# Local-attention transformer layers on one core: probabilities turned by VectorE in 32x32 blocks, values in groups of 32 rows, scores from 64x32 tiles, inverse roots by ln and exp with one refinement

**Profiler page.** The page is one execution under the profiler, slowest core; times in us unless marked ns, Lnnn a source line. Parts: engine busy times, 40 slices in busy tenths (PEclk is TensorE's granted clock), DMA queues, the critical chain, the costliest instruction groups (busy, mean ns, idle before and its releaser), DMA issues. The chain is left out here.

```text
span 4254.8 us, 100818 instructions
## 1 busy us (share of the span) xinstructions
PE 3916.9 (92%) x39488; PEld 3135.9 (74%) x39488; DVE 3122.6 (73%) x7181; ACT 2713.9 (64%) x4894; POOL 2073.6 (49%) x1217
## 2 busy tenths in 40 slices
PE   3787778999999999999999999999999999999997
PEld 2555546877887777777777877778787777877774
DVE  5555538877777877787777777777787777777872
ACT  0343445767677776767677676767767676767763
POOL 1000006655555655555565555655555655556550
PEclk7788989999999999999999999999999999999998
DMA  3222210000000000000000000000000000000000
GB/s 110 73 63 76 68 35 11 1 2 2 7 7 7 11 2 2 12 2 16 2 2 7 7 2 16 2 1 12 2 17 2 2 6 7 2 7 2 2 2 21
DMA packets 70627, 66.46 MB, mean 16 GB/s; under 512 B 5374, under 2 KB 65020, under 8 KB 70140
## 3 DMA queue, kind: packets, MB, share of 16 engines
q1 hardware_dynamic: 70156, 60.00, 5.1%
HBM read 38.76 MB, written 21.23 MB: 14 GB/s over the span
## 5 line engine op out<-in xcount | busy, mean ns | idle before, releaser
L1261 POOL TENSOR_TENSOR rot_a<-rot_a,rot_b 128x1024 f32<-128x1024 f32 x384 | 907.9, 2364 | 315.2 <-DVE rot_b L1082 312.0
L1278 POOL TENSOR_TENSOR probs<-probs,rden 128x512 f32<-128x512 f32 x384 | 400.4, 1043 | 1185.1 <-DVE rden L1150 1185.1
L703 PE MATMUL psum<-wqk,xs 128*128 128x256 f32 x3072 | 748.1, 387 | 82.9 <-ACT xs L917 42.2
L788 PEld LDWEIGHTS psum<-z_t,m_of 128*128 128x128 f32 x6144 | 734.4, 192 | 115.9 <-issue 114.4
L970 ACT COPY z_t<-psum 128x512 f32<-128x512 f32 x768 | 412.3, 588 | 625.4 <-PE psum L770 625.4
L1082 DVE TENSOR_TENSOR rot_a<-psum,rotary_table 128x512 f32<-128x512 f32 x768 | 526.1, 685 | 353.3 <-ACT sq L933 346.8
L788 PE MATMUL psum<-z_t,m_of 128*128 128x128 f32 x6144 | 749.6, 275 | 0.0
L703 PEld LDWEIGHTS psum<-wqk,xs 128*128 128x128 f32 x3072 | 568.9, 192 | 233.8 <-issue 115.6
L1270 POOL TENSOR_TENSOR rot_a<-rot_a,rnorm 128x1024 f32<-128x1024 f32 x384 | 730.7, 1903 | 0.0
L933 ACT ACTIVATE sq<-psum 128x512 f32<-128x512 f32 x768 | 448.0, 599 | 282.2 <-PE psum L703 282.1
L719 PE MATMUL psum<-ident,rot_a 128*128 128x128 f32 x3072 | 483.9, 280 | 49.8 <-ACT windows L955 49.0
(11 more groups left out here) (131 smaller groups left out, 6026.6 us busy)
## 6 DMA issues: line engine op xcount, KB each, us to landing
att_scratch<-att_parts SPq DMA_DIRECT2D x48, 384.0 KB, 3.3
att_stacked<-att_scratch SPq DMA_DIRECT2D x32, 576.0 KB
wqk<-w_qkv SPq DMA_DIRECT2D x24, 256.0 KB, 3.4
wvt<-w_vt SPq DMA_DIRECT2D x6, 512.0 KB, 4.8
wo<-w_o SPq DMA_DIRECT2D x6, 512.0 KB, 5.9
out<-x_rows SPq DMA_DIRECT2D x8, 256.0 KB, 3.4
w<-w SPq DMA_DIRECT2D x6, 341.0 KB
w<-w SPq DMA_DIRECT2D x12, 64.0 KB
```

What stands on the lines that cost most here:

```text
L703: last = pe.matmul(psum[:, RAW_A + half, i * 2 * P:(i + 1) * 2 * P], xs[:, u.n % 2, PAD + t * P:PAD + (t + 1) * P], wqk[:, u.pair].rearran ...
L788: last = pe.matmul(psum[:, OUT, u.member * P:(u.member + 1) * P], m_of[:, u.layer % 2, h, GROUP * second + i, :], z_t[:, u.two, h, i, :], ...
L1261: pool.tensor_tensor(a, a, b[:, :, ::-1, :], ALU.add).then_inc(rotated, 1)
L1278: pool.tensor_tensor(p, p, rden[:, u.two, :].unsqueeze(2).broadcast_to([P, 8, GK]), ALU.mult) \
```

**Old kernel.**

| | before |
| --- | --- |
| median of 3 runs | 4244.15 us |
| the profiled execution | 4256.53 us |
| its span | 4254.8 us |
| busy in the span: TensorE (matmul) | 3916.9 us (92%) |
| VectorE | 3122.6 us (73%) |
| ScalarE | 2713.9 us (64%) |
| GpSimd | 2073.6 us (49%) |
| projections of the units, from the first to the last start | 625.6 to 4130.4 us |

**Computes.**

```python
def attn_layer(x, Wqkv, qs, ksc, Wo):       # x: (8, 512, 128), token-shifted
    q, k, v = split(x @ Wqkv)               # 16 heads x 64
    q = l2norm(q) * qs; k = l2norm(k) * ksc
    q = q * cos * scale + rotate_half(q) * sin * scale
    k = k * cos / scale + rotate_half(k) * sin / scale
    # per window of 32 rows: 64 keys, the previous window and its own
    sim = einsum('bhwie,bhwje->bhwij', q, k) * 8   # masked band
    out = einsum('bhwij,bhwje->bhwie', softmax(sim), v)
    return out @ Wo

def ffn_layer(x, g, bln, W1, b1, W2, b2):
    xn = (x - mean) / sqrt(var + 1e-5) * g + bln
    a, gate = split(xn @ W1 + b1)
    return a * gelu(gate) @ W2 + b2

for i in range(6):
    x = attn_layer(shift_tokens(x), ...) + x
    x = ffn_layer(shift_tokens(x), ...) + x
```

**Patch.** It does these things at once. The transposes of the probabilities go from TensorE and ScalarE to one 32x32 block transpose on VectorE, one slot later than the weighing; the weighing itself (add_up, invert_sums, weigh) moves into the slot of the scores. The scores, per window one matmul on 128 rows by 32 columns with two heads' zero-padded keys beside each other, become two on 64 rows by 32 columns, one per head, and the value products take 32 rows (one window's keys) at a time, in four row groups that write four banks. Four banks are shared: they hold turned q, turned k and the scores of two heads, and later in the same slot the value products. One transpose per unit replaces two to four of the overlapping windows. Norms: GpSimd adds the two halves of the squares, VectorE sums half as many, ScalarE seeds the inverse root by ln and exp, GpSimd refines it with one Newton step. Rotation moves one slot earlier, and VectorE's order changes.

```diff
-    TURN_LAG, SCORE_LAG, WEIGH_LAG, COPY_LAG, VALUE_LAG, OUT_LAG = 4, 5, 6, 7, 10, 11
-    KEYS_LAG, ADD_LAG, NORM_LAG, SCALE_LAG = 3, 1, 2, 3
+    TURN_LAG, SCORE_LAG, WEIGH_LAG, VALUE_LAG, OUT_LAG = 4, 5, 6, 10, 11
+    KEYS_LAG, ADD_LAG, NORM_LAG, SCALE_LAG = 5, 1, 2, 3
...
-    STEPS = NEWTON + 1
+    STEPS = 4
...
-        k_t = sb("k_t", [P, 2, 2, W + N])
+        k_t = sb("k_t", [P, 2, W + N])
...
-        probs_t = sb("probs_t", [P, 2, NW, GROUP, W])
...
-        z_t = sb("z_t", [P, 2, 2, GROUP, P])
+        probs_t = sb("probs_t", [P, 2, NT * 2, GROUP, 2, W])
+        rows_of = sb("rows_of", [P, 2, NT, 2, C])
+        z_t = sb("z_t", [P, 2, GROUP * 2, P])
...
-        RAW_A, RAW_B, TURN, SCORE, Z_A, Z_B, OUT, FFN = range(8)
+        RAW_A, RAW_B, OUT, FFN = 0, 1, 6, 7
+        SHARED = 2
+        Q_BANK, K_BANK, SCORE = SHARED, SHARED + 1, SHARED + 2
...
-                if half == 0 and u.g % 2 and u.g >= 3:
-                    pe.wait_ge(norm_step, STEPS * ((u.g - 1) // 2))
                 for i in range(2):
                     t = 2 * half + i
                     last = pe.matmul(psum[:, RAW_A + half, i * 2 * P:(i + 1) * 2 * P],
@@ -711,66 +709,66 @@
                     return
                 if j == 0:
                     pe.wait_ge(scaled, u.g + 1)
-                    pe.wait_ge(windows_ready, u.g + 1)
-                else:
-                    pe.wait_ge(q_ready, u.g + 1)
+                    need(pe, z_ready, u.g + TURN_LAG - VALUE_LAG)
+                    need(pe, rows_ready, u.g + TURN_LAG - KEYS_LAG)
+                    if u.g < VALUE_LAG:
+                        need(pe, k_ready, u.g)
                 src = rot_a[:, u.a_buf].rearrange("p (t a d) -> p t a d", t=NT, a=2)
...
-            def turn_windows(u):
-
-                if u is None:
-                    return
-                need(pe, k_ready, u.g)
-                first, count, keys = window_part(u)
-                for i in range(count):
-                    w0 = W * (first + i)
-                    last = pe.transpose(psum[:keys, TURN, i * P:(i + 1) * P], xs[:, u.n % 2, w0:w0 + keys], ident[:])
-                last.then_inc(windows_turned, 1)
+            def take_shared(s):
+
+                if s - TURN_LAG < 0 or s - VALUE_LAG >= TOTAL:
+                    return
+                if s - TURN_LAG < TOTAL:
+                    pe.wait_ge(k_ready, s - TURN_LAG + 1)
+                else:
+                    pe.wait_ge(z_ready, s - VALUE_LAG)
+                    pe.wait_ge(rows_ready, min(s - KEYS_LAG, TOTAL))
+
+            def turn_rows(u):
+
+                if u is None:
+                    return
+                t, own = u.pair // 2, u.pair % 2
+                first = PAD + t * P - (0 if own else W)
+                pe.transpose(psum[:, SHARED, N // 2:N // 2 + P], xs[:, u.n % 2, first:first + P], ident[:]) \
+                    .then_inc(rows_turned, 1)
             def scores(u):
                 if u is None:
                     return
                 pe.wait_ge(k_ready, u.g + 1)
-                need(pe, p_ready, u.g - 1)
-                pe.matmul(psum[:, SCORE, :], identb[:], mask[:], start=True, stop=True)
+                need(pe, z_ready, u.g + SCORE_LAG - VALUE_LAG)
+                if u.g < VALUE_LAG:
+                    need(pe, centred, u.g)
+                for h in range(2):
+                    pe.matmul(psum[:, SCORE + h, :NT * GK], identb[:], mask[:], start=True, stop=True)
                 for t in range(NT):
                     for w in range(4):
-                        q0 = t * P + w * W
-                        last = pe.matmul(psum[W * w:W * w + W, SCORE, t * P:(t + 1) * P],
-                                         q_t[:, u.two, q0:q0 + W], k_t[:, u.two, :, q0:q0 + GK],
-                                         start=False, stop=True, skip_group_check=True)
+                        for h in range(2):
+                            q0, rows = t * P + w * W, slice(DH * h, DH * h + DH)
+                            last = pe.matmul(psum[W * w:W * w + W, SCORE + h, t * GK:(t + 1) * GK],
+                                             q_t[rows, u.two, q0:q0 + W], k_t[rows, u.two, q0:q0 + GK],
+                                             start=False, stop=True, skip_group_check=True)
                 last.then_inc(scored, 1)
-            def turn_probs(u):
-
-                if u is None:
-                    return
-                pe.wait_ge(weighed, u.g + 1)
-                if u.g + 1 < TOTAL:
-                    pe.wait_ge(centred, u.g + 2)
-                else:
-                    pe.wait_ge(p_ready, u.g)
-                for t in range(NT):
-                    last = pe.transpose(psum[:, SCORE, t * P:(t + 1) * P], probs[:, u.four, t * P:(t + 1) * P], ident[:])
-                last.then_inc(p_turned, 1)
-
-            def values(u):
-
-                if u is None:
-                    return
-                pe.wait_ge(p_ready, GROUP * (u.group + 1))
-                need(pe, z_ready, u.g)
-                for w in range(4):
-                    for h in range(2):
-                        rows = slice(DH * h, DH * h + DH)
-                        last = pe.matmul(psum[:, Z_A + h, w * P:(w + 1) * P],
-                                         windows[rows, u.n % 2, 4 * u.member + w + 2 - 2 * h, :],
-                                         probs_t[rows, u.group % 2, 4 * u.member + w].rearrange("p a q -> p (a q)"),
-                                         start=True, stop=True)
+            def values(u, s):
+
+                if u is None:
+                    return
+                pe.wait_ge(p_turned, GROUP * (u.group + 1))
+                if s - SCORE_LAG < TOTAL:
+                    pe.wait_ge(centred, s - SCORE_LAG + 1)
+                for own in range(2):
+                    for w in range(4):
+                        rows = slice(W * w, W * w + W)
+                        last = pe.matmul(psum[:, SHARED + w, 0:N // 2], rows_of[rows, u.n % 2, u.member, own, :],
+                                         probs_t[rows, u.group % 2, 2 * u.member + own].rearrange("p a h q -> p (a h q)"),
+                                         start=own == 0, stop=own == 1)
                 last.then_inc(zed, 1)
...
                 project(unit_at(s, 0), 1)
                 turn(unit_at(s, TURN_LAG), 0)
+                turn(unit_at(s, TURN_LAG), 1)
                 scores(unit_at(s, SCORE_LAG))
-                values(unit_at(s, VALUE_LAG))
-                turn(unit_at(s, TURN_LAG), 1)
+                project_out(unit_at(s, OUT_LAG))
                 ffn_first(s)
-                project_out(unit_at(s, OUT_LAG))
-                turn_windows(unit_at(s, KEYS_LAG))
-                turn_probs(unit_at(s, WEIGH_LAG))
+                take_shared(s)
+                turn_rows(unit_at(s, KEYS_LAG))
+                values(unit_at(s, VALUE_LAG), s)
...
-            def copy_q(u):
-                if u is None:
-                    return
-                act.wait_ge(q_turned, u.g + 1)
-                need(act, scored, u.g - 1)
-                act.copy(q_t[:, u.two, :], psum[:, TURN, :]).then_inc(q_ready, 1)
-
-            def copy_k(u):
-                if u is None:
-                    return
-                act.wait_ge(k_turned, u.g + 1)
-                act.copy(k_t[0:DH, u.two, 0, W:], psum[0:DH, TURN, :])
-                act.copy(k_t[DH:P, u.two, 1, W:], psum[DH:P, TURN, :]).then_inc(k_ready, 1)
-
-            def copy_windows(u):
-                if u is None:
-                    return
-                act.wait_ge(windows_turned, u.g + 1)
-                need(act, zed, PAIRS * (u.n - 2) + GROUP + min((u.pair + 1) // 2, 3) + 1)
-                first, count, keys = window_part(u)
-                act.copy(windows[:keys, u.n % 2, first:first + count, :],
-                         psum[:keys, TURN, 0:count * C].rearrange("p (w c) -> p w c", c=C)).then_inc(windows_ready, 1)
+            def copy_turned(u, j):
+                if u is None:
+                    return
+                act.wait_ge((q_turned, k_turned)[j], u.g + 1)
+                if j == 0:
+                    need(act, scored, u.g - 1)
+                    act.copy(q_t[:, u.two, :], psum[:, Q_BANK, :]).then_inc(q_ready, 1)
+                else:
+                    act.copy(k_t[:, u.two, W:], psum[:, K_BANK, :]).then_inc(k_ready, 1)
+
+            def copy_rows(u):
+                if u is None:
+                    return
+                act.wait_ge(rows_turned, u.g + 1)
+                need(act, zed, PAIRS * (u.n - 2) + GROUP + u.pair // 2 + 1)
+                act.copy(rows_of[:, u.n % 2, u.pair // 2, u.pair % 2, :], psum[:, SHARED, N // 2:N // 2 + P]) \
+                    .then_inc(rows_ready, 1)
...
-                for h in range(2):
-                    last = act.copy(z_t[:, u.two, h].rearrange("p a (w q) -> p w a q", w=4),
```

(179 more changed lines are left out.)

64 lines of the change are left out of this document (20 added, 44 removed).

**Effect.** New time over old: 1.079, so slower.

The kernel after takes 4584.97 us (median of four runs, 4573.35 to 4600.6) against 4248.05 us of the kernel before beside it (4242.29 to 4259.1): ratio 1.079, 95% interval 1.077 to 1.082, 337 us slower. The profiled execution after took 4573.35 us, its span is 4571.5 us.

What follows compares the result with a forecast made beforehand. The prediction took a loop once a slot, with TensorE waiting for scaled q and k, as the bound: 9.2 us plus 0.3 less 0.2, about 9.3; 384 slots add about 80 us, giving 4330 us, between 4080 and 4530.

Steps and rivals of the forecast that it cites:

- The work saved on TensorE: TensorE's slot of 9.1 us: turning probabilities, 0.60 us, goes, roughly 0.2 with the windows' transposes; about 8.6 us by work alone.
- The round: Loop once a slot from turning q and k through scores, exp, weighing and scaling back to the turn: 9.2 us.
- the scores were taken at 1.4 us: Score matmuls on TensorE, per slot: between 1.08 and about 2 us, as issue may pace them; 1.4 taken.
- VectorE's gating: Feed-forward gating on VectorE, inside the loop in two of eight slots; with unabsorbed TensorE feed-forward work, some 0.3 us on average.
- the average of 9.3 us a slot: Mean slot length: the loop's 9.2 us, plus 0.3 for feed-forward, less 0.2 for overlap; 0.2 more than before.
- the feed-forward block: Three output matmuls and the variance fill one TensorE slot in eight, not absorbed; with VectorE's gating some 0.3 us on average.
- overlap: Handovers and the start of the turn may overlap, taking 0.2 us off a slot.

**Why the prediction had the direction right and the size wrong.**

The main cause of the measured 337 us: TensorE's turn of q and k waits for GpSimd's scaling, which the change put behind the weighing of the same slot's scores, on a GpSimd that is itself held up in one slot of the eight of a sequence. With those two GpSimd operations swapped and nothing else changed, the kernel took 4291.66 us instead of 4584.97, so 293 us of the loss go with it. The same swap in the kernel before changed nothing (ratio 1.0012).

The mechanism was foreseen: TensorE saves work, but a round turn, scores, maxima, subtraction, exp, sum, reciprocal, weighing, scaling, turn closes once a slot, and TensorE waits for the scaled q and k. The prediction was 4330 us, between 4080 and 4530, for a kernel that took 4585. Term by term:

- **The work saved on TensorE was put about right**, at 0.5 us of a slot. Once the orders are mended, six of the eight slots run without half clock and do 0.45 to 0.88 us less work than before, 0.64 on average.
- **The round was put at 9.2 us and measured 9.12** on average, from a turn's start to the end of the scaling that releases the next turn, between 8.2 and 10.8 by slot. That it came so near is in part luck: the scores were taken at 1.4 us and took 0.86, while VectorE's gating, counted apart from the 9.2, lengthens two rounds of eight by about 1.5 us each.
- **The step that failed is the one from the round to the average of 9.3 us a slot.** The prediction added 0.3 us for the feed-forward block, for its work on TensorE and the gating on VectorE, and took off 0.2 for overlap. Measured, a turn follows the last by 10.12 us, 1.0 us more than the round. A slot lasts as long as whatever releases its turn last, and in three slots of eight that is something else than the scaling: the next turn comes 2.8, 2.3 and 2.2 us behind its end.
- **What released the turn in those three.** In the first TensorE waits for a copy on ScalarE, 3.10 us, which empties the banks that the turn now shares and stands behind gelu and two table loads, 4.04 us; that slot took 13.15 us for 10.65. In the second TensorE is busy with its own work. In the third the projection of the next sequence waits 1.90 us for a copy of x behind ScalarE's last copies; that wait ends the slot of 13.75 us, 9.15 before. The same slot begins with 2.6 us of waiting for the scaling, since GpSimd had waited 3.55 us for ScalarE's seed of the feed-forward norm's root before it served the round, and TensorE had only 7 us of work of its own there. With that refinement alone moved to the end of GpSimd's slot the kernel was 96 us faster; together with the swap and an earlier copy of x it took 4180.18 us, with the long slot at 7.46 us and 1.64 us of the idle time now in the slot behind it. All these were operations on engines with room in their busy share (ScalarE 64%, GpSimd 49% before), and the prediction never asked what stands ahead of the handover in the slots where they run. What the wait behind gelu is worth by itself wasn't tried; it is still there, 2.98 us of idle time in every sequence, in the fastest of the kernels.
- **Nothing was added for the granted clock, which was 1.00 in the layers before.** The long waits left TensorE at half clock (granted clock 0.50) for 401 us of the layers, 22 before. Matmuls that nobody reads, put into the waits, took 232 us of that away and made the kernel 97 to 106 us faster, 0.42 to 0.46 us for each. By that rate the 379 us more at half clock are 160 to 170 us, about half of the loss. A rough sum, an estimate from these traces: idle time between the projections rose from 125 to 491 us, 366 more; 160 to 170 for the clock; less 0.64 us of work in 383 slots, 245. That gives 280 to 290 us, where the stretch of the projections grew from 3503.2 to 3823.6 us, by 320. Part of the rest may be that slots with a wait are 0.2 us longer than work and idle time make them; this wasn't followed up.

These shares overlap, since the swap shortens waits and with them the half clock behind them. The swap's 293 us split again when the round was opened from its other side: with sums and weighing put back one slot behind the scores, and GpSimd's order left alone, the kernel took 4424.33 us, 161 us less. The ordinary slots in which TensorE had waited for the scaling were then within 0.25 us of those with the swap, but the long slot was not, 12.96 us for 11.36. So somewhat over half of the swap's gain goes with the round, and the rest, as the slots show it, with GpSimd's own queue ahead of one slot of eight. Another way to open the round was not tried: the scores are those of the unit turned one slot before and could stand ahead of the turn in TensorE's order.

**What to carry to other kernels.**

In a pipeline of slots, find for every engine's first wait the chain that releases it, and whether that chain begins in the same slot; if it does, the next slot's wait can't end before the whole chain has run, whatever the busy shares say. Then go slot by slot: each lasts as long as the longest of its releasers, and the mean of those maxima, 10.12 us here, lies above the mean round of 9.12 and above every engine's busy time per slot. Work that moves into a shared queue should stand behind what the bounding engine waits for next, and this has to be asked of the rare slots too, where a table load or a small operation with a remote seed sits in the same queue: here two slots of eight carried the net loss, and three moves in the engines' orders, without a changed instruction, were worth 405 us. Price TensorE's long waits above their length, by what the granted clock does behind them.

**What the runs showed of the hardware.**

- TensorE's granted clock has two levels here, 1.00 and 0.50. The Trainium skill, "TensorE: Matmul & The Clock Gate", section "What's actually happening", gives them as 2.4 and 1.2 GHz; the trace agrees as far as the ratio goes. In the kernel after, from slot 32 on, 41 of 41 waits of 2.6 us and 31 of 39 of 3.1 us were followed by the lower level within 1.5 us, of those of 1.9 us 22 of 43, of those of 1.3 us none of 17. With GpSimd's two operations swapped the waits of 1.6 us had it in none of 40 cases and those of 1.9 us in 7 of 43. So the length of one wait alone doesn't decide it.
- Scores as 64 matmul records of 64 rows by 32 columns, 64 columns each, took 0.86 us, where 32 records of 128 rows and 128 columns had taken 1.08. That is one record every 13 ns; the prediction had taken 1.4 us, for their issue.
- The values as 16 records of 32 rows and 256 columns in four row groups took 1.15 us, where 16 of 64 rows and 128 columns in two had taken 1.16: twice the groups at once paid for twice the columns and brought nothing more.
- On GpSimd the sum of the two halves of the squares, 128x512, took 1.27 us and the weighing of as many elements 1.04. VectorE's reduction of the squares fell from 1.21 to 0.65 us for it, so that 0.56 us less on VectorE were bought with 1.27 on GpSimd.
- A table load on ScalarE took 1.28 us, and gelu began 0.02 us behind it. The Trainium skill, "ScalarE: Activation LUTs", section "What ACT_TABLE_LOAD costs", states the same 1283 ns but another 1380 ns of drain with each switch; the trace doesn't show the drain: the load, gelu, the second load and the copy behind it follow each other within 0.02 us.
